# Moving the sum of one early product of the linear attention from VectorE to TensorE

### Which function is being tuned?

```python
k_exp = jnp.exp(k - jnp.max(k, axis=2, keepdims=True))
k_exp_cumsum = jnp.cumsum(k_exp, axis=2)
kv_outer = jnp.einsum('bhtc,bhtd->bhtcd', k_exp, v)
kv_cumsum = jnp.cumsum(kv_outer, axis=2)
kv = kv_cumsum / (k_exp_cumsum[..., None] + 1e-09)
xo = jnp.einsum('bhtc,bhtcd->bhtd', q, kv)
```

### Which lines change?

For the foreign tiles after the first, VectorE no longer adds product r = 3. TensorE multiplies it by the triangle itself, ahead of the sum `upto`, and the order of the first window becomes: product 3, `upto`, the three later products. GpSimd waits, before it writes product 3 of a tile, until TensorE has finished the first window of the tile before. Tile 2 keeps both adds.

```diff
@@ turned_outers (GpSimd)
                 for r in range(EARLY, BLOCK - WANT + 1):
+                    if r == EARLY:
+
+                        ge(pool, s("window_ps"), 2 * (CH * (t - 1) + 1) if n >= 2 else 0)
                     outer(t, r, single_at(r)).then_inc(s("place_done"), 1)
@@ window_sums (TensorE), c == 0
+                    def summed(weights, product, first, last):
+                        for h, at in enumerate(halves):
+                            if first:
+                                ge(pe, s("prod_done"), 2 * (g - 1) + h + 1)
+                            t_ = mm(bank[:, h, :], weights, product[:, at], start=first, stop=last)
+                            if last:
+                                t_.then_inc(s("window_ps"), 1)
+
+                    if t > NO:
+                        pe.wait_ge(s("place_done"), LATE * (t - NO) + 1)
+                        summed(tri, single_at(EARLY), True, False)
+                    pe.wait_ge(s("upto_done"), t - NO + 1)
+                    summed(tri, upto[t % 2], t == NO, False)
                     for w in range(1, WANT):
                         pe.wait_ge(s("place_done"), LATE * (t - NO) + BLOCK - WANT + 1 - EARLY + w)
-                        for h, at in enumerate(halves):
-                            if w == 1:
-                                ge(pe, s("prod_done"), 2 * (g - 1) + h + 1)
-                            mm(bank[:, h, :], before, product_at(t, w)[:, at], start=(w == 1), stop=False)
-                    pe.wait_ge(s("upto_done"), t - NO + 1)
-                    for h, at in enumerate(halves):
-                        mm(bank[:, h, :], tri, upto[t % 2][:, at], start=False, stop=True).then_inc(s("window_ps"), 1)
+                        summed(before, product_at(t, w), False, w == WANT - 1)
                     return
@@ add_place (VectorE)
                 else:
-                    dve.wait_ge(s("place_added"), t - NO + 1)
+                    if t == NO:
+                        dve.wait_ge(s("place_added"), 1)
                     v_.tensor_tensor(acc, acc, single_at(r), ALU.add).then_inc(s("upto_done"), 1)
@@ VectorE's main loop
-                    if foreign and more and c == 1:
-                        add_place(t + 1, EARLY)
```

### What does the profiler show before the change?

One profiled execution on the slowest core, in us unless ns is written; L12 is line 12 of the kernel. 1 busy time (PEld: TensorE's weight loads), 2 busy tenths in 40 slices (PEclk: granted clock), 3 DMA queues, 4 the chain that ended last, 5 costly groups with the idle time before them and its releaser, 6 DMA issues.

```text
span 568.5 us, 6659 instructions; the slowest of 8 cores (563.7 to 568.5 us)
## 1 busy us (share of the span) xinstructions
PE 488.2 (86%) x2028; PEld 320.3 (56%) x2028; DVE 446.0 (78%) x658; ACT 256.8 (45%) x422; POOL 357.5 (63%) x328
## 2 busy tenths in 40 slices
PE   4787759897998988686999999898899979978697
PEld 3553535363645644235667777675676556656475
DVE  0789996798998988785589867986867788898733
ACT  0342513452535343123445565543455734444996
POOL 3439965999999999900456676668585636455100
PEclk8988987998999999795899999998999999999999
DMA  8610100100101001000000000000000000000001
GB/s 248 231 32 6 37 1 1 38 37 2 37 0 38 0 1 37 1 0 1 0 2 0 1 1 2 0 2 0 2 1 1 1 1 1 1 1 0 1 0 37
DMA packets 3074, 11.42 MB, mean 20 GB/s; under 512 B 416, under 2 KB 1008, under 8 KB 2784
## 3 DMA queue, kind: packets, MB, share of 16 engines
q1 hardware_dynamic: 2448, 9.84, 5.4%
q10 hardware_dynamic: 288, 0.66, 0.5%
q0 software_dynamic: 304, 0.51, 0.4%
HBM read 10.49 MB, written 0.52 MB: 19 GB/s over the span
## 4 chain that ended last, share of the span: by engine, by line
PE 35%; DVE 27%; POOL 20%; issue 10%; ACT 5%; DVEq 0%; POOLq 0%; ACTq 0%
POOL x L525 5%; PE bank L1329 5%; PE bank L1331 5%; PE bank L1330 5%; POOL x L572 4%; DVE work L1886 4%; DVE work L1895 3%; PE bank L1180 3%; POOL work L525 2%; POOL h_lo L637 2%; PE bank L1360 2%; PE bank L1090 2%; POOL single_b L525 1%; PE bank L1105 1%; PE bank L1193 1%
## 5 line engine op out<-in xcount | busy, mean ns | idle before, releaser
L637 POOL TENSOR_TENSOR h_lo<-work,h_hi 128x512 fp32r<-128x512 f32 x81 | 105.2, 1301 | 120.4 <-ACT h_hi L879 113.7
L953 ACT ACTIVATE work<-bank,vec 128x512 f32<-128x512 f32 x81 | 55.7, 687 | 84.2 <-PE bank L1331 83.9
L1886 DVE SCALAR_TENSOR_TENSOR work<-bank,vec,work 128x512 f32<-128x512 f32 x81 | 60.8, 750 | 29.7 <-ACT work L953 18.7
L1329 PE MATMUL bank<-t_hi,w_lo 128*128 128x512 f32 x162 | 79.8, 492 | 0.0
L1330 PE MATMUL bank<-t_lo,w_hi 128*128 128x512 f32 x162 | 66.0, 407 | 0.0
L1331 PE MATMUL bank<-t_hi,w_hi 128*128 128x512 f32 x162 | 65.9, 407 | 0.0
L525 POOL TENSOR_TENSOR work<-work 128x1024 f32<-128x1024 f32 x23 | 55.9, 2448 | 14.7 <-ACT work L711 9.0
L879 ACT ACTIVATE h_hi<-work 128x512 fp32r<-128x512 f32 x81 | 50.7, 626 | 28.1 <-DVE work L1895 18.6
L525 POOL TENSOR_TENSOR x<-work 128x1024 f32<-128x1024 f32 x26 | 59.4, 2286 | 1.4 <-POOL b_part L549 0.3
L1895 DVE TENSOR_TENSOR work<-work,bank 128x512 f32<-128x512 f32 x72 | 49.5, 687 | 13.7 <-PE bank L1360 9.9
L1193 PE MATMUL bank<-work,shape_c 128*128 128x512 f32 x60 | 31.8, 655 | 19.7 <-DVE work L1673 18.9
(11 more groups left out here) (326 smaller groups left out, 1128.6 us busy)
## 6 DMA issues: line engine op xcount, KB each, us to landing
xT<-in_keys_x SPq DMA_DIRECT2D x8, 512.0 KB, 3.6
x<-in_token_x SPq DMA_DIRECT2D x1, 1792.0 KB, 21.4
x<-in_w_moe SPq DMA_DIRECT2D x1, 1728.0 KB, 15.6
x<-in_token_x SPq DMA_DIRECT2D x1, 512.0 KB, 8.5
tern_w<-in_tern_w SPq DMA_DIRECT2D x1, 512.0 KB, 3.9
out<-work SPq DMA_DIRECT2D x4, 128.0 KB, 1.9
w_l<-in_w_l SPq DMA_DIRECT2D x1, 458.0 KB, 22.0
shape_c<-in_shape_c ACTq DMA_DIRECT2D x1, 384.0 KB, 11.7
```

Of the source, the lines that this page charges most:

```text
L637: pl.tensor_tensor(h_lo[v % DEEP][:], hid[v % DEEP], h_hi[v % DEEP][:].bitcast(F32), ALU.subtract).then_inc(s("h_lo_done"), 1)
L953: a.activation(silu[v % DEEP], bank[:, v % 2, :], ACT.Silu, bias=vcol("b1", u) if u < PAIRS else vcol("sb1")).then_inc(s("silu_done"), 1)
L1329: mm(to, w_lo[:, blk, :], hi, start=start, stop=False)
L1886: v_.scalar_tensor_tensor(upb[v % DEEP], bank[:, 2 + v % 2, :], vcol("b3", u) if u < PAIRS else vcol("sb3"), silu[v % DEEP], ALU.add, ALU. ...
```

### How fast was the old version?

| what | before |
|---|---|
| median of three runs | 571.86 us |
| the profiled execution | 571.04 us |
| its span, slowest core | 568.5 us |
| PE (TensorE matmul) busy | 488.2 us, 86% |
| DVE (VectorE) busy | 446.0 us, 78% |
| POOL (GpSimd) busy | 357.5 us, 63% |
| ACT (ScalarE) busy | 256.8 us, 45% |
| chain that ended last | PE 35%, DVE 27%, POOL 20%, issue 10%, ACT 5% |

### What happened to the run time?

New time over old: 0.9876, so faster.

The kernel after takes 564.72 us, median of four runs (563.37 to 565.52), against 571.89 us before: a ratio of 0.9876, 95% interval 0.9854 to 0.9898. So 7.2 us came off, where 3 were forecast, and the time lies under the forecast range.

A forecast was written before the change was run, and what follows sets the result against it. TensorE was to take over from GpSimd as the limit. 17.5 us of idle less 11.3 us of new work gave 6.2 us at most, about half surviving as waits, so about 3 us off: 568.9 us, range 565.8 to 572.2.

The forecast's parts named there:

- GpSimd paces the foreign tiles, and the add costs it 0.98 us each: Foreign tiles: GpSimd never pauses in its 24.45 us cycle; VectorE's add of single_b stretches its product from 1.95 to 2.93 us.
- The forecast cycle: GpSimd's time per foreign tile after the change: 24.45 less 0.98, so 23.47 us.
- 5.9 us over six tiles: What GpSimd's shorter cycle, without VectorE's add of single_b, would save over the six foreign tiles.
- TensorE takes over as the limit and most of the gain is lost: Foreign tiles: with 1.88 us of new passes TensorE needs 24.29 us a cycle, leaving 0.16 us gain in a steady tile.
- TensorE's and VectorE's waits as the source of the gain: Over six tiles VectorE waits 10.6 us for single_b and TensorE idles 17.5 us at line 1193; removing the add frees this.
- That halved sum: Over the stage, 17.5 us idle less 11.3 us new work gives 6.2 us at most; about half survives as waits.
- The way to the other side: TensorE cannot use its idle time; about 0.5 us a tile joins the chain, six times, for 575 us; slower: chance 0.12.

### Why was the prediction wrong?

**The main cause of the measured gain.** GpSimd's queue sets the pace of this stage, before and after. VectorE's removed add, 128x1024 with both inputs in SBUF, stretched one GpSimd operation by about 0.98 us in each tile. Without it GpSimd needs 141.7 us for its part of the stage (to its last product) instead of 146.5, and the stage, from its start to the router matmuls, 165.4 instead of 171.3. Two runs show it: with an add of the same shape put back that waits for nobody, the kernel took 568.84 us and GpSimd's part 147.1 us; with a one-input reduction in that place, of the length that such an add has by itself, 563.31 and 141.7 us. The kernel took 571.89 us before and 564.72 after, so the add put back brings back 4.1 of the 7.2 us; on the median core's span it is 4.5, more than the 4.1 that the change had taken off there (565.3 to 561.2).

**GpSimd paces the foreign tiles, and the add costs it 0.98 us each: right.** The forecast cycle was 23.47 us, and 23.49 was measured. "5.9 us over six tiles" was a little high: GpSimd's part fell by 4.8, since in the last tile nothing was spared: the add of product 4, which began at 237.23 us before, with GpSimd's last product nearly done (its memset starts at 237.71), now falls among the last three, and they take 6.74 us in both kernels.

**"TensorE takes over as the limit and most of the gain is lost": wrong, and this is the step that failed.** The price was part of it. The forecast had a TensorE cycle of 24.29 us, from an idle time subtracted out of one cycle and 1.88 us for the new passes, which is the busy time that the profile models for four overlapping passes. From start to start four passes take 1.72 us, and the full cycle was 23.76. More important, the comparison took two steady cycles and not the stage. GpSimd's first two cycles were 24.36 and 24.03 us, so over the three full cycles of TensorE (71.30 us) it was GpSimd that took longer (71.86). Then the last tiles gave TensorE cycles of 21.61 and 19.87 us, waiting included, against GpSimd's 23.5: TensorE came to the last tile's product before GpSimd had written it and waited 1.43 us. With the new passes left out the kernel took 565.31 us, no less than with them; with four more passes a tile added to the kernel before it took 573.29, 1.8 us more for 10.3 us of work (4.3 us more on the median core).

**TensorE's and VectorE's waits as the source of the gain: wrong.** The forecast took 17.5 us of idle TensorE, less 11.3 us of new work, and halved it. But those waits were a consequence: TensorE waited for VectorE, VectorE for GpSimd's product 3 (`single_b`), and GpSimd for nobody. With the add moved behind the windows, so that it held up nobody, the kernel took 570.44 us (ratio 0.9987), and TensorE waited for GpSimd directly. That halved sum came out near 3 us by an argument that had the wrong limit in it.

**The way to the other side,** that the new passes would add to the chain because TensorE's idle time comes too late in the tile, did exist in the last tile alone. With four more passes a tile in the kernel before, the part behind GpSimd's last product grew by 1.6 us (24.8 to 26.4) and the rest of the stage by 0.1. In the kernel after no such price is seen: that part took 23.7 us with the new passes and 24.5 without them.

**What stays open.** GpSimd's part gives 4.8 us of the 7.2. The rest is argued from one profiled execution of each kernel, and these differ by 5.5 us (571.04 to 565.52). The three slowest cores of the kernel before took 171.7 us for the stage and 305.6 behind it, against medians of 165.4 and 305.1 after: 6.8 us. On the five others TensorE's granted clock behind the stage was back at 0.96 or more after 5 us instead of 10, and they took 301.8 to 303.1 us there. Why the low clock lasts longer on some cores, and after the change on all, no run shows.

### What carries over to other kernels?

Where two engines form a ring of waits, look for the one that waits for nobody: here GpSimd, with 0.3 us of waiting in 150. Its own operations, and what stretches them, are the price of the stage; the idle time of the others is no sum to draw from. Before an engine that is 0.3 us a tile slower is called the new limit, follow both to the last tile and see who waits for whom there. Moving an add off VectorE can pay through GpSimd, when both inputs lie in SBUF; counting VectorE's busy time (16.5 us less) or the engine that fills the chain (TensorE, 59%) would have named other causes. And where the time is that of the slowest core, look at the median core as well: here the one gained 7.2 us and the other 4.1.

### What did the runs show of the hardware?

- A GpSimd product of 128x1024 takes 1.95 us alone and 2.93 us beside one VectorE add with two SBUF inputs; the add takes 1.22 us when it starts just ahead of a GpSimd operation and 2.95 us when it starts just after one. In the kernel before, the product that was running when the add began at 155.89 us kept its time:

```profile
155.81 1.95 POOL L525 TENSOR_TENSOR x<-work 128x1024 f32<-128x1024 f32 x1
```

  The add ended at 158.84 us, 1.08 us after this product, and the next product, which began at 157.72, took 2.93 us. So these figures fit two engines that take turns: the one that comes second waits. The Trainium skill, GPSIMD Engine Reference, section Specifications, says that the SBUF interfaces are shared with VectorE, with contention for instructions that have two SBUF inputs; this case's traces agree, and the one-input reduction of 1.21 us, which left GpSimd at 1.95 and 2.37 us, agrees as well.
- The scan over 128x1024 (2.90 us of VectorE, two SBUF inputs) costs GpSimd twice as much as an add: the product that meets it takes 3.93 us where the neighbours take 1.95.
- Which GpSimd product is hit moves with the order of VectorE's queue: the products into tern_w took 2.93 us before and 1.95 after, those into xT the reverse. A single product's mean says nothing; the sum over the queue does.
- Four float32 matmul passes of 512 columns are shown as 1.88 us busy and follow one another at 1.72 us (granted clock 1.00, the 2.4 GHz level). For a full TensorE the second number is the price.
- TensorE's granted clock fell to 0.50, its 1.2 GHz level, around the router matmuls: on core 7 of the kernel before TensorE was busy 1.9 of the 7 us ahead of them, and then, with TensorE busy throughout, the clock stayed at 0.50 for 10 us. In that kernel the cores that had it back after 5 us took 301.8 to 303.1 us behind these matmuls' start, those that had it back after 10 us 305.5 to 305.7.
